# ScalarE's Softplus from PSUM, straight-line batches, and a ring of four weight pieces in a state-space decoder layer

**Trace summary.** One profiled execution on the slowest core, in us unless ns is written; L12 is line 12 of the kernel. 1 busy time (PEld: TensorE's weight loads), 2 busy tenths in 40 slices (PEclk: granted clock), 3 DMA queues, 4 the chain that ended last, 5 costly groups with the idle time before them and its releaser, 6 DMA issues. The chain is left out here.

```text
span 834.6 us, 12409 instructions
## 1 busy us (share of the span) xinstructions
PE 703.7 (84%) x4248; PEld 586.4 (70%) x4248; DVE 610.9 (73%) x673; ACT 556.2 (67%) x1543; POOL 372.6 (45%) x242
## 2 busy tenths in 40 slices
PE   4888699998998999989984696859379989984995
PEld 4788598797896987978963465739349779652442
DVE  5559799999999999999999995150115654627883
ACT  2539999999999999999999762432201011117882
POOL 1317478689687786886877961000001201000000
PEclk9989799999999999999998698979769999898998
DMA  9820200302002003020027002952422495611001
GB/s 249 281 101 1 89 2 2 111 1 89 24 0 89 22 1 111 0 89 22 0 89 265 18 22 64 245 152 103 153 90 93 151 251 175 186 38 47 27 26 38
DMA packets 38068, 73.39 MB, mean 88 GB/s; under 512 B 19361, under 2 KB 20385, under 8 KB 35970
## 3 DMA queue, kind: packets, MB, share of 16 engines
q1 hardware_dynamic: 33410, 51.82, 19.8%
q0 software_dynamic: 4608, 20.97, 8.1%
HBM read 57.17 MB, written 11.42 MB: 82 GB/s over the span
## 5 line engine op out<-in xcount | busy, mean ns | idle before, releaser
L1025 POOL TENSOR_TENSOR h<-h,bc 128x896 f32<-128x896 f32 x126 | 263.4, 2090 | 131.2 <-DVE h L1467 72.5
L1156 ACT ACTIVATE dA<-dt,a_neg 128x111 f32<-128x111 f32 x1024 | 292.6, 376 | 9.0 <-DVE h L1467 7.9
L1467 DVE TENSOR_TENSOR_SCAN h<-dA,u 128x896 f32<-128x896 f32 x128 | 257.1, 2010 | 11.7 <-ACT dA L1156 11.7
L1293 PE MATMUL yb<-h,ident 128*128 128x224 f32 x736 | 168.2, 377 | 28.3 <-POOL h L1029 13.1
L1293 PEld LDWEIGHTS yb<-h,ident 128*128 128x128 f32 x736 | 142.8, 202 | 46.7 <-issue 15.4
L1450 DVE TENSOR_TENSOR u<-u,bc 128x896 f32<-128x896 f32 x128 | 140.5, 1098 | 4.9 <-DVE u L1437 1.3
L1227 PE MATMUL pre<-hT,w_in 128*128 (+1 forms) x960 | 113.1, 278 | 1.8 <-DMA w_in<-in_L_attn_W_in_dram 1.5
L1227 PEld LDWEIGHTS pre<-hT,w_in 128*128 128x128 f32 x960 | 112.8, 195 | 2.2 <-issue 1.6
L1029 POOL TENSOR_TENSOR h<-h 128x448 f32<-128x448 f32 x70 | 79.3, 1133 | 5.5
L1304 PE MATMUL pre<-w_out,ym 128*112 128x512 f32 x128 | 58.3, 597 | 8.1 <-ACT z L1118 7.2
L1244 PE MATMUL pre<-hid,diag 128*128 128x112 f32 x512 | 59.8, 276 | 3.0 <-ACT hid L1067 3.0
(11 more groups left out here) (177 smaller groups left out, 971.2 us busy)
## 6 DMA issues: line engine op xcount, KB each, us to landing
raw<-in_L_ffn_w_dram POOLq DMA_DIRECT2D x16, 1024.0 KB, 9.6
bc<-bc_dram SPq DMA_DIRECT2D x8, 1792.0 KB, 6.4
kv<-in_ctx_dram SPq DMA_DIRECT2D x6, 750.0 KB
w_in<-in_L_attn_W_in_dram SPq DMA_DIRECT2D x8, 512.0 KB, 6.6
t_dram<-tern POOLq DMA_DIRECT2D x16, 256.0 KB, 4.4
w_out<-in_L_attn_W_out_dram SPq DMA_DIRECT2D x1, 2048.0 KB, 13.9
x_dram<-x SPq DMA_DIRECT2D x8, 224.0 KB, 2.3
w_in<-x_dram SPq DMA_DIRECT2D x1, 1792.0 KB, 22.3
```

Source lines behind the costliest of these rows:

```text
L1025: i = nc.gpsimd.tensor_tensor(states, states, of_states(bc[p], 1, k), ALU.mult)
L1156: i = nc.scalar.activation(dA[:, k % RA, (c * NU + n) * L + 1:(c * NU + n + 1) * L], dt[p][:, ct, 1:L], ACT.Exp, scale=a_neg[:, ct, state: ...
L1293: i = nc.tensor.matmul(yb[g % 2][:, 0:NC * L].rearrange("p (c t) -> p c t", c=NC), ident[:, :], h[:, k % RH, :, n, :], start=False, skip_g ...
L1467: nc.vector.tensor_tensor_scan(states, dA[:, k % RA, :], u[:, k % RU, 0:NC * NU * L], 0.0, ALU.mult, ALU.add).then_inc(scan_done, 1)
```

**Starting point.**

- time of the profiled execution: 836.5 us
- span of its profile: 834.6 us
- busy TensorE / VectorE / ScalarE / GpSimd: 703.7 / 610.9 / 556.2 / 372.6 us
- mean granted TensorE clock, share of full: 0.932
- ScalarE, seven stretches of 59 us from 58 to 471 us: 55.80, 57.82, 58.60, 58.42, 58.60, 58.59, 55.85 us busy
- one pass for the sum of absolute values over a piece, ScalarE (L339): 1911 ns, 8 of them
- a table load of ScalarE: 1283 ns
- instructions: 12409

**Computes.**

```python
# state space: d_inner 1024, 16 states, per batch
hidden, gate = split(layernorm(x) @ W_in + b_in)
conv_out = silu(depthwise_conv(hidden) + conv_b)
dt_in, Bm, Cm = split(conv_out @ W_x)
delta = softplus(dt_in @ W_dt + b_dt)
h_t = exp(delta_t * A) * h_{t-1} + delta_t * x_t * B_t ;  y_t = sum_n h_t * C_t
x = x + ((y + conv_out * d_param) * silu(gate)) @ W_out + b_out
# cross attention: keys and values are the context and the rows themselves, one head of width 512
x = x + softmax(q @ k.T / sqrt(512)) @ v @ wo.T
# feed-forward: w1 is 2048 x 512, w2 is 512 x 2048
weight_quant(w) = clip(round(w / mean|w|), -1, 1) * mean|w|
activation_quant(x) = clip(round(x * 127 / max|x|), -128, 127) * max|x| / 127   # per row
x = x + bitlinear(gelu(bitlinear(layernorm(x), w1)), w2)
```

**Patch.** The step size is made by one Softplus activation for each channel tile, out of PSUM, in place of a biased copy, four passes of ScalarE and three of VectorE. The hardware loop over the middle six batches is written out. In the tail the pieces of the weights have four buffers instead of two and are read once; each weight's mean is taken when its four pieces are there, and the ternary passes are spread over three periods. Three tiles instead of five are loaded early for the feed-forward, and its first tile goes up ahead of the last pair's output projection.

```diff
-    NT, EARLY = B * L // P, (B - 2) * L // P
+    NT, EARLY = B * L // P, (B - 4) * L // P
+    ABS_EARLY = ((), (2, 3), (4, 5), ())
+    ABS_LATE = ((0, 1), (), (6, 7), ())
+    TERN = {1: ((), (0, 1), (2, 3), (4, 5)), 2: ((6,), (7,), (), (8, 9, 10)), 3: ((11,), (12, 13), (14, 15), ())}
...
-        raw = [sb(f"raw{i}", [P, 4 * DM]) for i in range(2)]
+        raw = [sb(f"raw{i}", [P, 4 * DM]) for i in range(PIECES)]
-        xt = sb("xt", [P, NT, DM])
+        xt = room[:, 2 * KD * DM:2 * KD * DM + NT * DM].rearrange("p (n d) -> p n d", n=NT)
...
             def _(pool):
-                for i in range(2 * PIECES):
-                    due(pool, wabs_done, i - 1)
-                    load_piece(i, f1_in)
-                for i in range(2 * PIECES):
-                    if i < 2:
-                        pool.wait_ge(wabs_done, 2 * PIECES - 1 + i)
-                    else:
-                        pool.wait_ge(tern_ready, 2 * (i - 1))
-                    load_piece(i, f2_in)
-                    if i:
-                        store_turn(2 * i - 2)
-                        store_turn(2 * i - 1)
-                store_turn(TURNS - 2)
-                store_turn(TURNS - 1)
+                pool.wait_ge(xr_in, 16)
+                for i in range(PIECES):
+                    load_piece(i)
+                for i in range(PIECES):
+                    store_turn(2 * i)
+                    store_turn(2 * i + 1)
+                    load_piece(PIECES + i)
+                for t in range(TURNS // 2, TURNS):
+                    store_turn(t)
...
+                def mean_of(w):
+                    pe.wait_ge(wabs_done, PIECES * (w + 1))
+                    for c in range(PIECES):
+                        m = nc.tensor.matmul(K[5][:, w:w + 1], ones[:, :], wsum[:, PIECES * w + c:PIECES * w + c + 1],
+                                             start=(c == 0), stop=(c == PIECES - 1))
+                    m.then_inc(wsum_psum, 1)
...
             # TensorE, in a period, ahead of the value projection (L693)
+                    if not this:
+                        pe_turn_rows(pe, 0)
+                    if j == 1:
+                        mean_of(0)
+                        pe.wait_ge(winv_step, 1)
...
             # TensorE, behind the value projection and the first scores (L708)
                     else:
-                        pe_turn_rows(pe, 0)
-                    if j == 1:
-                        pe.wait_ge(wabs_done, 2 * PIECES)
-                        ...
+                        pe.wait_ge(w1T_in, 16)
+                        pe_up(pe, 0)
+                    if j == 2:
+                        mean_of(1)
...
             def run(eng, period):
-                period(0, 0, False, True, True)
-                with eng.Fori(0, PAIRS - 1) as j:
-                    for i in (1, 2):
-                        period(2 * j + i, i % 2, True, True, True)
-                period(B - 1, 1, True, True, False)
-                period(B, 0, True, False, False)
+                for b in range(B + 1):
+                    period(b, b % 2, b > 0, b < B, b < B - 1)
...
-                    def keep_z(b):
-                        act.wait_ge(conv_ready, b + 1)
+                    def steps_of(b, p):
+                        due(act, dtx_ready, GROUPS * (b - 1))
                         for half in range(2):
                             act.wait_ge(z_psum, 2 * b + half + 1)
                             for c in range(4):
                                 ct = 4 * half + c
-                                i = nc.scalar.activation(z[:, ct, :], (pre0, pre1)[half][:, c * L:(c + 1) * L],
-                                                         ACT.Identity, bias=vec[:, ct, BDT:BDT + 1])
+                                i = nc.scalar.activation(dt[p][:, ct, :], (pre0, pre1)[half][:, c * L:(c + 1) * L],
+                                                         ACT.Softplus, bias=vec[:, ct, BDT:BDT + 1])
                             i.then_inc(z_ready, 1)
-                    def exp_of(b, p): ...     # Abs, Exp(-x), Identity + 1 (ScalarE)
-                    def ln_of(b, p): ...      # Ln (ScalarE)
-                    def softplus_sum(b): ...  # max(z, 0) + e, softplus_lost and softplus (VectorE)
...
             # VectorE and ScalarE, feed-forward: moments and 1/sigma of the last tiles
-                dve_up(dve, 1, 1)
-                ffn_moments(dve, EARLY, NT - EARLY)
...
+                    if t == 1:
+                        ffn_moments(dve, EARLY, NT - EARLY)
```

More of the change, by code:

```diff
@@ L30 @@
     hid=(0, 0), mix=(3, 4), gate=(6, 7), xp=9, dtp=11, out=(13, 14), last_out=(0, 7),
-    z=12, parts=14, lost=15, res=15, last_res=11, sp=1,
-    kh=2, raw=5, silu=8, kx=10, el=12, ln=15,
+    z=12, res=15, last_res=11,
+    kh=2, raw=5, silu=8, kx=10,
     halved=(0, 2, 3, 4, 6, 7, 11, 13, 15),
@@ L57, in tail_blocks @@
     TURNS = 4 * PIECES
+    ABS_EARLY = ((), (2, 3), (4, 5), ())
+    ABS_LATE = ((0, 1), (), (6, 7), ())
+    TERN = {1: ((), (0, 1), (2, 3), (4, 5)), 2: ((6,), (7,), (), (8, 9, 10)), 3: ((11,), (12, 13), (14, 15), ())}
     NT = B * L // P
-    EARLY = (B - 2) * L // P
+    EARLY = (B - 4) * L // P
     assert KC * KP == S and KP <= P and KEYS <= 512 and B == 8 and NT * P == B * L and KD == 4
@@ L102, in tail_blocks @@
         probT = [sb(f"probT{q}", [P, KC + 1, L]) for q in range(2)]
-        xt = sb("xt", [P, NT, DM])
+        xt = room[:, 2 * KD * DM:2 * KD * DM + NT * DM].rearrange("p (n d) -> p n d", n=NT)
         fstats, fmv = sb("fstats", [P, NT, 6]), sb("fmv", [P, NT, 2])
         flnv, frstd = sb("flnv", [P, NT]), sb("frstd", [P, NT])
-        gl = [r[:, :] for r in raw]
+        gl = [r[:, :] for r in raw[0:2]]
         hn, y = sb("hn", [P, DM]), [sb(f"fy{p}", [P, DM]) for p in range(2)]
@@ L117, in tail_blocks @@
         wv_psum, wo_psum, wvT_ready, woT_ready = sem("wv_psum"), sem("wo_psum"), sem("wvT_ready"), sem("woT_ready")
-        f1_in, f2_in, t_stored = ([sem(f"{n}{i}") for i in range(2)] for n in ("f1_in", "f2_in", "t_stored"))
+        f_in = [sem(f"f_in{i}") for i in range(PIECES)]
+        t_stored = [sem(f"t_stored{i}") for i in range(2)]
         wabs_done, wsum_psum, winv_step = sem("wabs_done"), sem("wsum_psum"), sem("winv_step")
@@ L270, in _ @@
                 load_kv(3)
[L271 to L275, removed]
+                sp.wait_ge(oT_psum, 2)
+                load_kv(4)
+                load_kv(5)
+                store_rows(0)
                 for p in range(2):
@@ L278, in _ @@
                 sp.dma_start(w1T[:, :, :], t1_dram, transpose=True).then_inc(w1T_in, 16)
-                store_rows(2)
-                sp.wait_ge(x2_stored, 48)
+                sp.wait_ge(oT_psum, 4)
+                load_kv(6)
+                load_kv(7)
+                store_rows(1)
+                sp.wait_ge(x2_stored, 32)
                 load_tiles(0, EARLY, 0)
@@ L284, in _ @@
                 sp.dma_start(w2T[:, :, :], t2_dram, transpose=True).then_inc(w2T_in, 16)
+                store_rows(2)
                 store_rows(3)
@@ L301, in _, with load_piece @@
             def _(pool):
-                def load_piece(i, arrived):
+                def load_piece(i):
                     src, k = piece_of(i)
-                    dst = raw[i % 2][:, :].rearrange("p (k d) -> p k d", k=4) if k == 4 else raw[i % 2][:, :]
-                    nc.gpsimd.dma_start(dst, src).then_inc(arrived[i % 2], 16)
+                    t = raw[i % PIECES]
+                    dst = t[:, :].rearrange("p (k d) -> p k d", k=4) if k == 4 else t[:, :]
+                    nc.gpsimd.dma_start(dst, src).then_inc(f_in[i % PIECES], 16)
                 def store_turn(t):
@@ L335, in sum_abs @@
                 def sum_abs(i):
-                    act.wait_ge(f1_in[i % 2], 16 * (i // 2) + 16)
+                    act.wait_ge(f_in[i % PIECES], 16 * (i // PIECES) + 16)
                     due(act, wabs_done, i)
-                    nc.scalar.activation(w2T[:, 0:4, :].rearrange("p h d -> p (h d)"), raw[i % 2][:, :],
+                    nc.scalar.activation(w2T[:, 0:4, :].rearrange("p h d -> p (h d)"), raw[i % PIECES][:, :],
                                          ACT.Abs, accum_out=wsum[:, i:i + 1]).then_inc(wabs_done, 1)
@@ L378, in period @@
                         nc.scalar.copy(qT[:, 0:2, :, :], pairs_of(K[0])).then_inc(qT_ready, 1)
-                    if j == 0:
-                        sum_abs(0)
-                        sum_abs(1)
+                        for i in ABS_EARLY[j]:
+                            sum_abs(i)
                     if late:
@@ L394, in period @@
                         rstd_of(2, B - 2, 2)
-                        sum_abs(2)
                     if not this:
-                        ffn_rstd(act, 0, EARLY, 1)
+                        act_up(act, 0, 0)
                     if late:
@@ L404, in period @@
                         keep_keys(2 * j + 1, (K[1], K[6], K[7], K[4]))
-                        if j == 1:
```

(114 more changed lines are left out.)

4 lines of the change are left out of this document (removed).

**Estimate beforehand.** The prediction took full ScalarE and VectorE to bound the state stage, TensorE after the change, and TensorE with waits for data to bound the tail: 833.7 - 19 (state stage) - 22 (tail) = 793 us, range 779 to 812.

**After the run.** Faster: a run takes 2.7% less time than it did.

The changed kernel takes 809.75 us (median of 4 runs, 808.52 to 814.3) against 833.38 us before: ratio 0.9731, interval 0.9686 to 0.9775. That is 23.6 us less, where about 40 were forecast.

| profiled execution | before | after |
|---|---|---|
| time / span | 836.5 / 834.6 us | 809.66 / 807.8 us |
| one batch, (last - first start of the conv's Silu) / 6 | (412.6 - 79.9) / 6 = 55.45 us | (414.9 - 75.0) / 6 = 56.65 us |
| tail begins | 515.05 us | 518.24 us |
| tail lasts | 319.6 us | 289.6 us |

The account below looks back on a forecast made before the run.

Parts of the forecast that it names:

- the state space part: State stage before the tail: lighter ScalarE and VectorE work was to save 19 us together, 16 over seven batches plus 3.
- 22 us from the tail: Tail: net saving forecast from fewer waits for data, after 5 us lost in the third pair.
- x1's rows arrive earlier, pieces behind them: Tail, read of x1: rows come some 10 us earlier, but two pieces issued behind them are needed too; net 2 us.
- second pair: wait for a piece of the weights, and the clock behind it: Tail, second pair: wait for re-read pieces and its surroundings go, about 14 us, plus 3 us from matmuls at lower clock.
- third pair: two sums now ahead of its projection: Tail, third pair: two absolute sums now stand before the second weight's average; 5 us lost.
- last pair and feed-forward: Tail, last pair: store and reload, 3.09 + 3.81 us, with two moments, leave the chain; 8 us saved.
- the store and the reload: Tail, last pair: these, 3.09 and 3.81 us, were claimed to leave the chain, within a saving of 8 us.
- I count 2.3 us a batch: State stage: VectorE loses 3.2 us a batch, but TensorE, busy 52.4 us, then bounds it, so only 2.3 us is saved.
- the first batch's step: State stage, first batch: making the step size, which nothing hides, was to become 3 us shorter.
- the count stayed at four a batch: State stage, ScalarE: table loads were to stay four a batch, Softplus taking the logarithm's place.
- the form of the code: State stage: straight code instead of the loop was counted as nothing, the engines showing no gap to win.

**Why the forecast was right in direction and missed the state space part.**

The measured 809.75 us lies within the range of 779 to 812 us, near its slow end, and 17 us above the 793 us named. Of the terms, one failed, and the others were off in size. That the time fell inside the range is partly luck: the state space part missed its forecast by 22 us, and a tail that gave more than forecast made up for a part of it. With 22 us from the tail and the state space part as it was measured, the kernel would have taken about 833.4 - 22 + 2.4 = 814 us.

**The main cause of the measured gain** is the tail, 319.6 us before and 289.6 us after, and in it the wait of the second pair. With the changed tail and the state space part as before, the kernel took 807.36 us, 26.6 us less than before; the forecast had 22 us. The table below goes by the two profiled executions, in which the tail differs by 30.0 us, as the one of before was 2.8 us above its median. Term by term, by how much earlier each point of the tail comes, counted from the tail's start:

| step | forecast | measured |
|---|---|---|
| x1's rows arrive earlier, pieces behind them | 2 | 5.3 (second pair's first projection at 42.0 instead of 47.3) |
| second pair: wait for a piece of the weights, and the clock behind it | 17 | 22.3 (19.2 to the output projection, 3.1 within it) |
| third pair: two sums now ahead of its projection | -5 | -3.6 |
| last pair and feed-forward | 8 | 6.0 |
| sum | 22 | 30.0 |

The second row is the main one, and a run bears it out: with the kernel before kept as it was and only the sum over the second weight left out, that wait went and the kernel took 811.36 instead of 834.05 us. The forecast took it for a wait for pieces read again. It was a wait for the last of the eight pieces of the first reading: with two buffers its read could be issued only at 595.85 us, when the sum over an earlier piece had freed one, and both means were made only when all eight were summed. The forecast took the chain's wait for the DMA, 11.55 us, with some 2.5 us around it. The stall was larger: TensorE stood idle for 16.96 us, as absolute sums on ScalarE came ahead of the DMA and behind it, and then took 3.6 us, at half the clock, for the sixteen records of one-column matmuls that make the means. In the third row the new wait leaves TensorE idle for 5.18 us and leaves a slower output projection behind it (9.38 us instead of 6.87), but the kernel before had itself stood idle there for 4.16 us, behind a store of ternary weights, which the forecast did not count. In the last row the reason was partly mistaken: the store and the reload were to leave the chain, and they did not. Four tiles instead of two are now loaded late, and their moments stand in VectorE's program ahead of the normalising of the third tile, which had long been loaded; so the chain after has the store at 727.21, the reload of 5.14 us and four moments up to 739.14. Of the 6.0 us, 3.7 were there already at the end of the last output projection, ahead of which the first tile now goes up, and 2.3 came behind it.

**The step that failed** is the state space part: "I count 2.3 us a batch", 19 us in all. Measured, a batch became 1.2 us longer (56.65 for 55.45 us), and the part ends 3.2 us later: the first batch's step gave more than the 3 us forecast for it, the second batch's Silu coming 4.9 us earlier, six longer batches took back 7.2, and the last stretch 0.9. The forecast took the busiest engine left, TensorE with 52.4 us, as what a batch would take. But a batch was set by a ring, before the change as after it: ScalarE works from the end of the tap sums (the convolution, on TensorE) to the step size, TensorE from there through the output projection, which needs the PSUM bank that the step is read from, to the next tap sums. Before, this round took 24.75 + 30.59 = 55.3 us, and the only wait inside it was 0.56 us. Busy shares do not show such a ring. What the change took away, four passes of ScalarE and three of VectorE, came behind the point where that bank is read, and so lay outside the ring; taking them away could shorten the round by less than 1 us, to the 54.4 us of the run below that needs no table load there. What it put in is a table load: the count stayed at four a batch, as forecast, but the load that stood before the logarithm, late in the batch, now stands before the bank is read. Before, the biased copy needed none. TensorE's wait there grew from 1.2 to 2.6 us, and in four of six batches its clock fell to one half behind it, which made eight matmuls take 5.38 instead of 3.68 us. The distances between output projections show both: 55.9 us where the clock stayed full, 57.6 where it fell, and 55.2 to 55.5 before. The Softplus itself was not the cost: eight of them take 2.07 us, the eight copies took 1.98.

Three runs settle this. With an exponential in place of Softplus, which leaves the true step out and needs no table load of its own, the kernel took 792.81 us and a batch, from one output projection to the next, 54.4. With the Softplus and both of its table loads kept, but one slot earlier on ScalarE, it took 792.1 us and a batch 53.7, where it was 55.3 before: some 1.7 us of the expected 2.3 us a batch do exist, and one number in the order of the work decided whether they were had. With the loop written out and the old softplus kept, beside the same tail, it took 808.7 us against 807.36 in the loop, with batches of 55.5 us, so the form of the code is not the cause. The changed tail alone, 807.36 us, was 2.4 us below the whole change.

The table load lasts 1.283 us in the trace, and the first Softplus starts 1.31 us after the end of the decays ahead of it (257.88 to 259.19). The Trainium skill, "ScalarE: Activation LUTs", section "What ACT_TABLE_LOAD costs", gives the same 1283 ns and adds a drain of about 1380 ns to each switch to another set of tables; no such drain shows in this gap, and the measurement decides.

The granted clock went from 1.00 to 0.51 and 0.50 behind the wait of 2.62 us and back to 1.00 some 4 us into the matmuls, that is from 2.4 to 1.2 GHz and back. The Trainium skill, "TensorE: Matmul & The Clock Gate", section "Part 1: The HAM clock gate", names these two as the states that one sees of this gate. The trace agrees: the slices of 1 us around this wait stand at 0.50, 0.51 or 1.00, but for the one of 0.78 in which the clock rose.

What stays open: why the clock fell behind the same wait of 2.6 us in four batches and stayed full in two; how much of the tail's last row each of its causes brought; and what the loop would do beside the Softplus, as the form of the code was measured beside the old softplus only.

**What to carry to other kernels.**

Before counting what a lighter engine saves, follow one period around: which engine reads what the next one needs, and is the removed work between those two points or behind them? A batch whose engines are all nearly full can still be a ring, and a faster pass outside it only makes the other engines wait. When a function moves, its table load moves too: put it where nobody waits for the output behind it, here one slot earlier, and look for the wait in the profile rather than at the busy shares.

**What the runs showed of the hardware.**

- Eight Softplus over 128x112 out of PSUM took 2.07 us, the eight biased copies that they replaced 1.98 us; the function itself costs 0.1 us more in all, its table 1.283 us each way.
- In the 36 batches of the other six traces, TensorE waits of 0.4 to 1.2 us ahead of the output projection left its clock full; in the changed kernel, waits of 2.6 us lowered it in four of six. A wait that was 1.4 us longer so cost TensorE up to 3.1 us.
- The read of x1's 1.8 MB landed in 11.8 us with no weight pieces beside it, and in 22.3 us with two pieces issued 5 us ahead of it and two more in its course. With the pieces issued behind it the second pair began 5.3 us earlier in the tail, more than the 2 us net that were forecast.
